# Four fused convolution blocks: weights laid out by the host, and no stage for turning them

### What is the reference?

```python
def reference(x, ...):
    x = _L0_conv_ref(x, ...)   # 2x2 sums and differences (wavelet); sparse attention on the low band,
                               # depthwise + 1x1 convs and group norms on the high bands; then a feed-forward
    x = _L1_conv_ref(x, ...)   # relu(bn(adder(conv(relu(bn(adder(conv(x))))))) + x)
    x = _L2_conv_ref(x, ...)   # two 3x3 convs with weights and activations quantised to 4 bits
    x = _L3_conv_ref(x, ...)   # residual block, then a deformable 3x3 conv (gather at computed places), 1x1 conv
    return x

def _adder3x3(x, w):           # sums of absolute differences in place of products
    patches = ...              # (N, H, W, C * 9)
    return [-sum(abs(patches - wf[co]), -1) for co in range(64)]

def quantize_weight(w, w_bit):
    n = 2.0 ** w_bit - 1.0
    wt = tanh(w)
    wt = wt / (2.0 * max(abs(wt))) + 0.5
    return 2.0 * ste_round(wt * n) / n - 1.0
```

### Which lines change?

- The host hands over weights already turned, halved or placed on block diagonals, the input as (half and channel) x (image and pixel), and all small vectors in one array. Constants are packed into four arrays.
- In the attention stage the input is loaded in four DMAs, one per image of both halves. ScalarE scales each by 0.5 as it lands, and VectorE makes the bands in two parts of two images. Query matmuls wait for their three weight blocks and the low band alone.
- The adder-weights stage is gone. The negated weights, their signed sums and the masked sums are made by VectorE inside the feed-forward stage, ahead of the second statistics.
- Quantisation works on turned weights in place (128 partitions, 64 output columns per tap). Turning the quantised weights in adder layer 0 is gone.
- In the sampler the turns of the weights on TensorE and their copies on VectorE and ScalarE are gone.
- The stores of zeros to the gather tables read from a padded tile that is idle then, in place of a tile of their own.

```diff
 @@ attention @@
-                        for h in range(HALVES):
-                            load(X[64 * h:64 * h + 64, PX * b:PX * b + PX],
-                                 A["x"][NB * h + b].rearrange("c y x -> c (y x)"))
-                    for n in SMALL:
-                        load(K[n][:, :], C[n])
...
+                        sp.dma_start(X[:, PX * b:PX * b + PX], A["x"][:, PX * b:PX * b + PX]).then_inc(pixels[b], 16)
+                    sp.dma_start(VECS[:, :], A["vec"]).then_inc(w_rest, 16)
+                    sp.dma_start(W0[:, 3:17, :].rearrange("p s o -> p (s o)"), A["w0"][:, 3 * 128:17 * 128])\
+                      .then_inc(w_rest, 16)
+                    sp.dma_start(K2[:, :], C["second"]).then_inc(w_rest, 16)
+                    sp.wait_ge(w_rest, 48)
...
+                    a.dma_start(W0[:, 0:3, :].rearrange("p s o -> p (s o)"), A["w0"][:, 0:3 * 128]).then_inc(w_qkv, 16)
+                    a.dma_start(K1[:, :], C["first"]).then_inc(consts, 16)
+                    for b in range(NB):
+                        a.wait_ge(pixels[b], 16)
+                        a.activation(xh[:, b].rearrange("p y x -> p (y x)"), X[:, PX * b:PX * b + PX], ACT.Copy,
+                                     scale=0.5).then_inc(scaled, 1)
...
-                    for s in range(17):
-                        mm = t.matmul(PS[:, 5 + s // 8, 64 * (s % 8):64 * (s % 8) + 64], rawx[:, s, :],
-                                      K["ident"][0:64, 0:64], start=True, stop=True)
-                    mm.then_inc(w_ps, 1)
-                    t.wait_ge(w_sb, 2)
-                    t.wait_ge(ll_done, 2)
+                    t.wait_ge(w_qkv, 16)
+                    t.wait_ge(ll_done, 3)
...
-                    v.tensor_scalar(xh[:, :, :, :].rearrange("p b y x -> p (b y x)"), X[:, :], 0.5, None, ALU.mult)
...
+                    for b in (0, 2):
+                        two = slice(b, b + 2)
+                        v.wait_ge(scaled, b + 2)
...
+                        v.drain().then_inc(ll_done, 1)
+                        v.tensor_tensor(inner[0], su[1][:, two], su[0][:, two], ALU.subtract)
...
-                    for h in range(HALVES):
-                        for c in range(3):
-                            n = min(8, 17 - 8 * c)
-                            v.tensor_scalar(W0[:, 8 * c:8 * c + n, 64 * h:64 * h + 64],
...
 @@ feed_forward @@
+                    g.memset(P2[:, :, :, :], 0.0)
...
+                    for i in range(2):
+                        v.tensor_scalar(AN[i][:, :, :], AW[i][:, :, :], -1.0, None, ALU.mult)
+                    v.drain()
+                    for i in range(2):
+                        v.tensor_tensor(signed[:, i, :], AN[i][:, :, :].rearrange("p t o -> p (t o)"),
+                                        K["adder_sign"], ALU.mult)
+                    v.drain()
+                    for i in range(2):
+                        v.tensor_reduce(total[:, i, :], signed[:, i, :].rearrange("p (t o) -> p o t", t=TAPS), AX.X,
+                                        ALU.add)
+                    v.drain()
+                    for i in range(2):
+                        for h in range(HALVES):
+                            v.tensor_scalar(WSUM[i][:, :].rearrange("p (j h i) -> p j h i", j=NJ, h=2)[:, :, h],
+                                            total[:, i, :].rearrange("p (j i) -> p j i", i=NI),
+                                            K["half_nat"][:, h:h + 1], None, ALU.mult)
                     for k in range(NBANK):
                         v.wait_ge(r_sb, k + 1)
 @@ the stage of its own @@
-        def adder_weights(st, sb, sem):
...
-        phase(adder_weights)
 @@ Quantiser, in adder layer 0 @@
-                for i in range(2):
-                    a.activation(RAW2[0:64, i, :, :], RAW2[0:64, i, :, :], ACT.Tanh)
+                a.activation(QW[:, :, :], QW[:, :, :], ACT.Tanh)
...
-            def pe_turn(self, t):
...
-            def dve_weights(self, v):
...
 @@ sampler @@
-            def weights_pe(t, part):
...
-            def weights_act(a, part):
...
+                    sp.dma_start(WBall[:, :, :, :].rearrange("p i t o -> p (i t o)"), A["l3"]).then_inc(loads, 16)
+                    sp.dma_start(GP[:, :], C["grids"]).then_inc(gridded, 16)
+                    sp.dma_start(GROW[:, :], C["grid_rows"]).then_inc(gridded, 16)
+                    sp.dma_start(DCall[:, :], A["dc"]).then_inc(taps, 16)
```

More of the change, by code:

```diff
@@ L127, in constants @@
     c["spread"] = (p[:, None] % 32 == p[None] % 32) * 1.0
+    for pack, names in PACKS.items():
+        c[pack] = np.concatenate([c.pop(n) for n, _ in names], 1)
     return {n: np.ascontiguousarray(a, dtype=np.float32) for n, a in c.items()}
[L131 to L138, removed]
+PACKS = {
+    "first": (("ident", 128), ("sum8", 128), ("half_nat", 2), ("head", 16), ("sub", 4), ("slots", 64)),
+    "second": (("mean8", 128), ("mean4", 128), ("mean_pair", 128), ("adder_out", 512), ("adder_x", 128),
+               ("to_nat", 128), ("adder_sign", 576)),
+    "grids": (("grid_base", STEPS * GK), ("hat", TILES + 1), ("spread", 128)),
+    "grid_rows": (("grid", PX), ("place", 128)),
+}
@@ new lines, with twice @@
+V0_FIELDS = (("attn_gn_g", 1), ("attn_gn_b", 1), ("he_gn1_g", 3), ("he_gn1_b", 3), ("he_gn2_g", 3), ("he_gn2_b", 3),
+             ("ffn_gn1_g", 2), ("ffn_gn1_b", 2), ("ffn_gn2_g", 1), ("ffn_gn2_b", 1), ("alpha", 1))
+V12_FIELDS = ("he_gn1_g", "he_gn1_b", "he_gn2_g", "he_gn2_b")
+VF_FIELDS = ("ffn_gn1_g", "ffn_gn1_b")
+VEC = (("V0", 24), ("V12", 4 * 3 * NB), ("VF", 2 * 2 * NB), ("HE", 3 * TAPS), ("BNV", 4), ("BV2", 8), ("BV3", 16),
+       ("BIAS3", 5))
+L3_CONVS = ("rb_w1", "rb_w2", "off_w")
+def twice(a):
+    return np.concatenate([a, a], 0)
@@ new lines, in taps_first, with on_diagonal, laid_out @@
+def taps_first(w):
+    o = w.shape[0]
+    t = np.zeros((CH, TAPS, CH), np.float32)
+    t[:, :, 0:o] = w.reshape(o, CH, TAPS).transpose(1, 2, 0)
+    return twice(t.reshape(CH, TAPS * CH))
+def on_diagonal(w):
+    d = np.zeros((HALVES, CH, HALVES, CH), np.float32)
+    for h in range(HALVES):
+        d[h, :, h, :] = w.T
+    return d.reshape(128, 128)
+def laid_out(a):
+    p = np.arange(128)
+    pch = NI * (p // 32) + p % NI
+    f = {}
+    f["x"] = a["x"].reshape(HALVES, NB, CH, PX).transpose(0, 2, 1, 3).reshape(128, NB * PX)
+    qkv, pw = a["L0_conv_qkv_w"], a["L0_conv_he_pw_w"]
+    w1, w2 = a["L0_conv_ffn_w1"], a["L0_conv_ffn_w2"]
+    blocks = [qkv[64 * s:64 * s + 64] for s in range(3)] + [a["L0_conv_proj_w"]]
+    blocks += [pw[64 * so:64 * so + 64, 64 * si:64 * si + 64] for so in range(3) for si in range(3)]
+    blocks += [w1[64 * s:64 * s + 64] for s in range(2)] + [w2[:, 64 * s:64 * s + 64] for s in range(2)]
+    f["w0"] = np.concatenate([on_diagonal(w) for w in blocks], 1)
+    columns = {}
+    for name, n in V0_FIELDS:
+        if name == "alpha":
+            columns[name] = np.broadcast_to(a["L0_conv_alpha"].reshape(1, 1), (128, 1))
+        else:
+            columns[name] = twice(a["L0_conv_" + name].reshape(n, CH).T)
+    v = {"V0": np.concatenate([columns[n] for n, _ in V0_FIELDS] + [np.zeros((128, 24 - 21), np.float32)], 1)}
+    v["V12"] = np.concatenate([np.repeat(columns[n], NB, 1) for n in V12_FIELDS], 1)
+    v["VF"] = np.concatenate([np.repeat(columns[n], NB, 1) for n in VF_FIELDS], 1)
+    v["HE"] = twice(a["L0_conv_he_dw_w"].reshape(3, CH, TAPS).transpose(1, 0, 2).reshape(CH, 3 * TAPS))
+    v["BNV"] = np.stack([a["L1_conv_" + n][pch] for n in ("bn1_g", "bn1_b", "bn2_g", "bn2_b")], 1)
+    v["BV2"] = twice(np.stack([a[f"L2_conv_{n}{i + 1}"] for n in ("gamma", "beta", "mean", "var") for i in range(2)], 1))
+    v["BV3"] = twice(np.stack([a["L3_conv_" + n][q] for q in range(4) for n in ("rb_bn1", "rb_bn2", "bn1", "bn2")], 1))
+    bias = np.zeros((CH, 5), np.float32)
+    for i, n in ((0, "rb_b1"), (1, "rb_b2"), (2, "dc_b"), (4, "off_b")):
+        bias[0:a["L3_conv_" + n].shape[0], i] = a["L3_conv_" + n]
+    v["BIAS3"] = twice(bias)
+    f["vec"] = np.concatenate([v[n] for n, _ in VEC], 1)
+    for i in range(2):
+        f[f"conv{i}"] = taps_first(a[f"L1_conv_conv{i + 1}_w"])
+        f[f"add{i}"] = taps_first(a[f"L1_conv_add{i + 1}_w"])
+    f["quant"] = np.concatenate([taps_first(a[f"L2_conv_w{i + 1}"]) for i in range(2)], 1)
+    f["l3"] = np.concatenate([taps_first(a["L3_conv_" + n]) for n in L3_CONVS], 1)
+    dc = a["L3_conv_dc_w"].reshape(CH, DG, CG, TAPS).transpose(1, 3, 2, 0)
+    gathered = np.zeros((4 * 128, CH), np.float32)
+    gathered[0:GK * CG] = dc[:, 0:NTAP].reshape(GK * CG, CH)
+    dense = np.broadcast_to(dc[:, NTAP:].reshape(DG * NDENSE, 1, CG, CH), (DG * NDENSE, 128 // CG, CG, CH))
+    f["dc"] = np.concatenate([gathered.reshape(4, 128, CH).transpose(1, 0, 2).reshape(128, 4 * CH),
+                              dense.reshape(DG * NDENSE, 128, CH).transpose(1, 0, 2).reshape(128, -1),
+                              on_diagonal(a["L3_conv_cv2_w"].reshape(CH, CH))], 1)
```

(103 more changed lines are left out.)

284 lines of the change are left out of this document (47 added, 237 removed).

### What did one profiled run look like?

How to read it: one execution, slowest core, us unless ns; L and a number is a source line. 1 busy time by engine, 2 the same in 40 slices (tenths; PEclk the granted TensorE clock), 3 DMA queues, 4 the chain that set the end, 5 groups by cost and what they waited for, 6 DMA issues and landing times. The chain is left out here.

```text
span 3878.7 us, 60473 instructions
## 1 busy us (share of the span) xinstructions
PE 3162.5 (82%) x23158; PEld 1230.7 (32%) x23158; DVE 3063.5 (79%) x3298; ACT 2905.2 (75%) x2967; POOL 907.0 (23%) x975
## 2 busy tenths in 40 slices
PE   3777649999999999999999999997476776776665
PEld 2555424233333333323333333332122222222212
DVE  5888667999999999699999999993566666656555
ACT  0777424999999999589999999991466656556564
POOL 1100000000000000000000000000777777777775
PEclk7667668999999999999999999998677777887677
DMA  2200000000000000000000000001113123222211
GB/s 48 105 1 1 1 3 1 1 2 2 1 1 1 2 2 1 1 1 2 1 2 1 1 2 1 2 1 33 52 53 74 53 61 72 57 62 65 58 53 43
DMA packets 117243, 89.66 MB, mean 23 GB/s; under 512 B 96496, under 2 KB 98064, under 8 KB 116956
## 3 DMA queue, kind: packets, MB, share of 16 engines
q0 software_dynamic: 28672, 58.78, 5.3%
q1 hardware_dynamic: 80124, 25.52, 2.9%
q10 hardware_dynamic: 8160, 1.35, 0.2%
HBM read 65.60 MB, written 19.96 MB: 22 GB/s over the span
## 5 line engine op out<-in xcount | busy, mean ns | idle before, releaser
L1588 ACT ACTIVATE adder_layer_Z<-adder_layer_CP,AN 128x2048 f32 x984 | 1873.8, 2010 | 37.1 <-PE PS L1535 36.3
L1535 PE MATMUL PS<-adder_layer_Z,c_adder_out 128*32 128x512 f32 x16896 | 1845.0, 594 | 62.3 <-ACT adder_layer_Z L1588 33.7
L1644 DVE TENSOR_SCALAR adder_layer_Z<-adder_layer_CP,AW 128x2048 f32 x1128 | 1370.1, 1281 | 35.5 <-PE PS L1535 31.6
L1535 PEld LDWEIGHTS PS<-adder_layer_Z,c_adder_out 128*32 128x32 f32 x16896 | 642.8, 110 | 1264.3 <-issue 1201.3
L2065 POOL DMA_INDIRECT sampler_G<-neighbours,sampler_IDX x896 | 854.4, 954 | 342.0 <-issue 272.7
L1651 DVE SCALAR_TENSOR_TENSOR adder_layer_Z<-adder_layer_CP,AW,adder_layer_Z 128x1024 f32<-128x1024 f32 x384 | 476.4, 1282 | 33.5 <-issue 33.5
L2343 ACT ACTIVATE sampler_HY<-PS,G_hat 128x512 f32<-128x512 f32 x512 | 308.5, 685 | 226.2 <-PE PS L2222 140.4
L2231 PE MATMUL PS<-sampler_HXM,G_spread 32*128 32x512 f32 x128 | 97.2, 848 | 196.3 <-DVEq L2148 195.7
L2115 DVE TENSOR_TENSOR sampler_G<-sampler_G,PS 128x1792 f32<-128x1792 f32 x64 | 129.4, 2021 | 156.4 <-DMA sampler_G<-neighbours,sampler_IDX 152.3
L2345 ACT ACTIVATE sampler_HY<-sampler_HY 128x2048 f32<-128x2048 f32 x128 | 244.5, 1910 | 9.3 <-issue 0.7
L1492 POOL MEMSET adder_layer_CP<- 128x4624 f32 x2 | 7.9, 3954 | 1022.9 <-POOLq L1487 1022.7
(11 more groups left out here) (390 smaller groups left out, 2734.6 us busy)
## 6 DMA issues: line engine op xcount, KB each, us to landing
sampler_G<-neighbours,sampler_IDX POOLq DMA_INDIRECT x896
neighbours<-top_k_zero SPq DMA_DIRECT2D x16, 578.0 KB, 7.2
neighbours<-sampler_HT SPq DMA_DIRECT2D x232, 32.0 KB, 1.9
X<-in_x SPq DMA_DIRECT2D x8, 256.0 KB, 6.0
out<-X SPq DMA_DIRECT2D x8, 256.0 KB, 3.3
neighbours<-sampler_HT ACTq DMA_DIRECT2D x24, 32.0 KB, 2.1
P<-in_L_conv_conv_w SPq DMA_DIRECT2D x4, 144.0 KB
P<-in_L_conv_add_w SPq DMA_DIRECT2D x4, 144.0 KB
```

Of the source, the lines that this page charges most:

```text
L1535: mm = t.matmul(PS[32 * j:32 * j + 32, k, :], K["adder_out"][:, 32 * i:32 * i + 32], Z[:, r % SLOTS, j, c:c + BANK], start=False, stop=Fal ...
L1588: op = a.activation(z(r, j), seen(ch, ty, tx), ACT.Relu, bias=ANf[:, weight(ty, tx, j, i)])
L1644: op = v.tensor_scalar(z(r, j), seen(ch, ty, taps[0]), AWf[:, weight(ty, taps[0], j, i)], 0.0, ALU.subtract, ALU.max)
```

### What were the times without the change?

| before | |
|---|---|
| time, median of 3 runs | 3880.95 us (3878.17 to 3881.11) |
| span of the profiled execution | 3878.7 us |
| TensorE, VectorE, ScalarE, GpSimd busy | 82%, 79%, 75%, 23% |
| first query matmul of the attention stage starts | 33.98 us |
| first matmul of adder layer 0's convolution starts | 593.83 us |
| first VectorE distance map of adder layer 0 starts | 642.01 us |
| sampler stage starts; first gather starts | 2650.25 us; 2721.79 us |
| bytes moved by DMA | 89.66 MB in 117,243 packets |

### What was predicted before the run?

The change was taken to act only where the kernel is a chain, so time leaving the chain comes off the end: 14 + 22 + 7.5 + 0.5 = 44 us saved, giving 3837 us, between 3825 and 3851 us.

### What happened to the run time?

Faster: a run takes 1.2% less time than it did.

The changed kernel took 3831.01 us (median of 4 runs, 3829.02 to 3835.35) against 3880.95 us before: a ratio of 0.9876, 95% interval 0.9864 to 0.9887, that is 49.9 us less.

What follows compares the result with a forecast made beforehand.

Steps and rivals of the forecast that it cites:

- the start: Start of kernel: first query matmul waits only for input and three weight blocks, starts near 20 us, not 33.98; 14 us saved.
- the adder-weights stage: Between feed-forward and adder layer 0's convolution: the stretch from 571.48 to 593.83 us all goes; 22 us saved.
- the quantised weights: Before the first distance map: VectorE's 3.11 us wait and 2.99 us copies go, quantising passes 1.5 us shorter; 7.5 us saved.
- the sampler: Sampler's start: the first convolution with turned weights waited for VectorE's activations, not for weights; 0.5 us saved.
- The convolution's clock: Adder layer 0's convolution: the range allowed TensorE to begin it at a lower clock after idle time; no separate size given.
- The sums inside the feed-forward: Feed-forward: sums added to VectorE, about 6 us, fit into the 10.87 us it waited there for ScalarE.
- the way to a slower kernel that the forecast named: Sampler: re-placed tiles make each of 896 gathers 0.06 us longer, adding 54 us, 3891 us; slower had chance 0.01.

### Why the prediction held

The forecast was 3837 us, between 3825 and 3851, with the gain made of 14 us at the start, 22 at the adder-weights stage, 7.5 at the quantised weights and 0.5 in the sampler: 44 us. Measured were 49.9 us. The two stretches of weight turning came out within 1 us of the forecast, by its mechanism in the main. The start was mis-sized and its path partly wrong, and the sampler's gain did not reach the end.

- **Main cause.** The adder weights no longer have to be turned on TensorE in a stage for which all other work waited. The stage went, with 21.9 us of the 49.9, from the feed-forward's last copy to the convolution; the forecast had 22. The same 72 identity matmuls and their copies put back alone, with no sums, made that stretch 18.6 us longer, and the kernel took 3854.57 us against 3831. The sums alone in a stage of their own made it 5.7 us longer. These two add up to more than 21.9 because in the old stage the first layer's sums ran beside the turning.
- **The convolution's clock.** The forecast allowed for a convolution that starts at a lower clock after TensorE's idle time. Its first 72 matmuls ran faster instead, in 9.32 us after 12.15 us of idle time, where they had taken 10.31 us behind the turning. With the turning put back they took 10.26. Over the first 10 us the granted clock was 0.84 in place of 0.77. So about 1 us more belongs to the stage that went.
- **The sums inside the feed-forward** were to fit into a wait of 10.87 us. They did: they took 5.4 us, 5.27 us of the wait were left, and with the sums moved behind the feed-forward the wait was 10.87 us again and the kernel took 3837.62 us.
- **The start: the step that was mis-sized.** The forecast had the input land near 15 us, the matmul at 20 and 14 us saved. The last image was there at 10.01 us, the matmul began at 17.08, and 16.9 us were saved. The 15 us came from two thirds of the bytes that had landed by 18.96 us; that proportion alone gives 12.6, and nothing in the forecast accounts for the rest. The larger miss is that the loads changed their shape with their order: one load now fills 128 partitions where two filled 64 each. With the input in halves again it moved at 237 to 255 GB/s in place of 323 to 430, and the last image was scaled from 13.34 us, 3.3 later. The forecast also missed in the other direction: it let VectorE's passes follow the last image at once. But VectorE makes the high bands of the first two images before it turns to the last two, so it took up that pair at 13.64 us, 2.6 us after the last image was scaled. That the gain came out only 2.9 us above the forecast is in part luck, since the two misses offset each other. With all loads waited for again, the matmul began at 26.65 us and the kernel took 3843.48 us: the order of the waits is worth 8.3 to 9.6 us of the 16.9. The lower figure, an estimate, leaves out 1.28 us in which ScalarE loads a table behind that wait.
- **The quantised weights**: 7.5 us forecast, 8.2 seen between the convolution's start and the first VectorE distance map. With only the turn of the quantised weights and its copies put back, the map came 7.2 us later; the other 1.0 is the faster start of the convolution. The term was sized well, its split less so: 6.1 us were put down to the turn and 1.5 to shorter quantising passes, but with the turn in place short passes alone gain nothing: VectorE then waits 4.29 us for the turn in place of 3.11.
- **The sampler**: 0.5 us forecast. Its first gather gained 1.0 us on the stage's start, the end of the span gave 1.1 back, so no gain is shown. The gathers took 955 ns in place of 954, so the way to a slower kernel that the forecast named, 0.06 us more for each, did not happen.

The three places sum to 47.0 us in the traces and the spans differ by 48.2. The runs that put the old waits, the stage's turning or the quantised turn back, each for itself, cost 11.6 to 22.7 us against the second measurement of the changed kernel, 3831.88 us, which is 2 to 5 us more than their own stretch in the trace. The scatter of TensorE's clock ahead of the feed-forward may be part of it: the top-k stage of one and the same changed kernel took 6.3 us more in one execution than in another. That measurement and these three were also taken on different chips; the kernel before took 3880.79 us beside the one and 3879.13 beside the others, so the excess may be 1.7 us larger. The run with the sums in a stage of their own, on the chip of the second measurement, shows none: 5.7 us in the trace and 5.7 in the time. What makes the excess of the three isn't settled.

### What carries over to other kernels?

Look for the stretches of a kernel in which the chain runs through one engine and the rest stand by, here the two turnings of 22 and 7 us in 3,880: work that the host can do ahead was worth its full length there. In the sampler, where the turning ran beside other work, taking it out showed no gain at the end. Small VectorE work that has no home belongs into a wait of that engine that the trace shows, not into a stage: 5.4 us of sums cost nothing in such a wait and 5.7 us in a stage. Let each step wait only for what it reads. And price a load by its shape as well as by its bytes: loads of 512 KB over 128 partitions ran at 323 to 430 GB/s here, pairs of 256 KB over 64 at 237 to 255.

### What did the runs show of the hardware?

- Loads of 256 KB to 64 partitions, one after the other on both halves, moved 237 to 255 GB/s; loads of 512 KB to 128 partitions with the same rows of 4 KB ran at 323 to 430 GB/s. The Trainium skill, page "SBUF — State Buffer", section "Can I just issue two DMAs to hit both halves?", says that only one transfer over all 128 partitions uses all ports; these rates fit that, though ports themselves are in no trace.
- A run of 72 identity matmuls of 64 columns kept TensorE busy for 17.43 of 19 us and the granted clock stayed at 0.50, the lower level of 1.2 GHz, all the while. The convolution's first 72 matmuls behind it took 10.26 us, against 9.32 where TensorE had been idle for 12.15 us. So 17 us of small turns did not raise the clock for the convolution. After 17.88 us of idle time the same 72 matmuls took 9.85 us.
- The same kernel's top-k stage took 351.14 us in one execution and 357.42 in another, at a granted clock of 0.68 and 0.62, with the busy times of VectorE, ScalarE and GpSimd unchanged to half a microsecond.
- The last VectorE copy of the feed-forward ended at 553.53 us and the first instruction of the next stage, on GpSimd, began at 553.85 us: 0.32 us for the barrier between them.
